# A fused attention and MLP block: the first residual is normalised by adding the negative mean on POOL

## What was changed

Steps 1 to 6: ACT sums up a copy scaled by -1/128, not 1/128, so that the sum is the negative mean; its square is the same as before. Steps 0 and 7: POOL makes the negative mean in an instruction of its own between the two that make the reciprocal standard deviation, once for each half step. The normalising instruction then adds this value and multiplies, where it subtracted the mean and multiplied.

```diff
-        mean_1 = sb("mean_1", [P, TILES])
+        negm_1 = sb("negm_1", [P, TILES])
...
+        negm = sb("negm", [P, ST])
...
-        def mean_of_residual(m, t):
+        def minus_mean(m, t):
             if m in XB:
-                return mean_1[:, ST * m + t:ST * m + t + 1]
-            return mv[:, t, 0:1]
+                return negm_1[:, ST * m + t:ST * m + t + 1]
+            return negm[:, t:t + 1]
...
-                nc.gpsimd.tensor_tensor(msq_1[:, lo:hi], mean_1[:, k], mean_1[:, k], ALU.mult).then_inc(b_moments, hi - lo)
+                nc.gpsimd.tensor_tensor(msq_1[:, lo:hi], negm_1[:, k], negm_1[:, k], ALU.mult).then_inc(b_moments, hi - lo)
...
                 nc.gpsimd.tensor_tensor(veps[:, lo:hi].unsqueeze(2), mv[:, lo:hi, 1:2], eps_sb[:, lo:hi].unsqueeze(2),
                                         ALU.add).then_inc(b_veps, hi - lo)
+                nc.gpsimd.tensor_scalar(negm[:, lo:hi].unsqueeze(2), mv[:, lo:hi, 0:1], -1.0, 0.0, ALU.mult, ALU.add)
                 pool.wait_ge(b_veps, done(m, hi))
...
-                    last = nc.gpsimd.tensor_scalar(xn2[:, t, :], x1_sb[:, ST * m + t, :], mean_of_residual(m, t),
-                                                   rstd[:, t:t + 1], ALU.subtract, ALU.mult)
+                    last = nc.gpsimd.tensor_scalar(xn2[:, t, :], x1_sb[:, ST * m + t, :], minus_mean(m, t),
+                                                   rstd[:, t:t + 1], ALU.add, ALU.mult)
...
-                    nc.scalar.activation(x_sb[:, t, :], x1_sb[:, t, :], ACT.Identity, scale=1.0 / DIM,
-                                         accum_out=mean_1[:, t:t + 1]).then_inc(b_sums, 1)
+                    nc.scalar.activation(x_sb[:, t, :], x1_sb[:, t, :], ACT.Identity, scale=-1.0 / DIM,
+                                         accum_out=negm_1[:, t:t + 1]).then_inc(b_sums, 1)
```

## What the kernel has to compute

```python
scale = t_emb @ w_scale
offset = t_emb @ w_offset
h = layer_norm(x) * scale + offset
q, k, v = h @ wq / sqrt(128), h @ wk, h @ wv     # 16 heads of 8
q, k = rotary_pos_emb(q), rotary_pos_emb(k)
y = softmax(q @ k.T) @ v                         # per sequence and head
x = x + y @ wo                                   # the first residual
h2 = layer_norm(x, mlp_ln_scale)                 # what the change touches
h2 = gelu(h2 @ w1) @ w2                          # 128 -> 512 -> 128
return x + h2
```

## The kernel as it stood

| what | value |
|---|---|
| median of three runs | 157.17 us |
| the profiled execution's own time | 157.05 us |
| span of its profile | 155.2 us |
| PE busy | 138.7 us (89%) |
| DVE busy | 121.2 us (78%) |
| ACT busy | 109.0 us (70%) |
| POOL busy | 117.3 us (76%) |
| granted TensorE clock | 1.00 over the whole span |

### Its profile

How to read it: one execution, slowest core, us unless ns; L and a number is a source line. 1 busy time by engine, 2 the same in 40 slices (tenths; PEclk the granted TensorE clock), 3 DMA queues, 4 the chain that set the end, 5 groups by cost and what they waited for, 6 DMA issues and landing times. The chain is left out here.

```text
span 155.2 us, 5747 instructions
## 1 busy us (share of the span) xinstructions
PE 138.7 (89%) x2148; PEld 101.3 (65%) x2148; DVE 121.2 (78%) x210; ACT 109.0 (70%) x327; POOL 117.3 (76%) x182
## 2 busy tenths in 40 slices
PE   6787898797988869999999999969996999999992
PEld 5655466635646665767585768566854886958992
DVE  6779899999999799999998779956999775344021
ACT  4992624996982999449889939954498848984530
POOL 8978989989859898968798799895689107861910
PEclk9999999999999999999999999999999999999999
DMA  4996112310114210024311100122001126011231
GB/s 133 267 276 169 46 47 71 101 26 0 42 48 112 54 44 4 0 70 111 81 38 30 47 4 0 36 57 57 17 25 29 37 76 177 0 37 39 70 101 36
DMA packets 17788, 10.14 MB, mean 65 GB/s; under 512 B 2528, under 2 KB 16864, under 8 KB 17760
## 3 DMA queue, kind: packets, MB, share of 16 engines
q1 hardware_dynamic: 16816, 9.18, 21.9%
q10 hardware_dynamic: 944, 0.59, 1.4%
HBM read 3.21 MB, written 2.10 MB: 34 GB/s over the span
## 5 line engine op out<-in xcount | busy, mean ns | idle before, releaser
L1169 PE MATMUL bank_o<-w_sb,gelu 128*128 128x128 f32 x256 | 33.4, 278 | 0.0
L1169 PEld LDWEIGHTS bank_o<-w_sb,gelu 128*128 128x128 f32 x256 | 31.0, 191 | 3.7 <-issue 3.2
L1159 PE MATMUL bank_s<-nT,w1s_sb 128*128 128x512 f32 (+1 forms) x80 | 31.7, 515 | 0.8 <-ACT nT L944 0.8
L950 ACT ACTIVATE gelu<-bank_s 128x512 f32<-128x512 f32 (+1 forms) x40 | 19.2, 511 | 8.4 <-PE bank_s L1159 6.6
L938 ACT ACTIVATE expd<-shifted 128x1024 f32<-128x1024 f32 x16 | 16.9, 1056 | 8.9 <-DVE shifted L420 8.9
L427 DVE STREAM_TRANSPOSE eT<-expd 128x1024 f32<-128x1024 f32 x16 | 19.6, 1232 | 2.1 <-ACT expd L938 2.1
L759 POOL TENSOR_TENSOR sin_qk<-swap_qk,rope_sb 128x512 f32<-128x512 f32 (+1 forms) x16 | 18.2, 1139 | 4.0 <-issue 3.0
L417 DVE TENSOR_REDUCE neg_max<-bank_s 128x32 f32<-128x1024 f32 x16 | 19.4, 1213 | 1.9 <-PE bank_s L1121 1.6
L420 DVE TENSOR_TENSOR shifted<-bank_s,neg_max 128x1024 f32<-128x1024 f32 x16 | 19.6, 1225 | 1.5
L787 POOL TENSOR_SCALAR xn<-x_sb,mean,rstd 128x128 f32<-128x128 f32 x24 | 18.8, 796 | 0.6
L1159 PEld LDWEIGHTS bank_s<-nT,w1s_sb 128*128 128x128 f32 x80 | 13.5, 190 | 7.6 <-issue 7.0
(11 more groups left out here) (88 smaller groups left out, 277.4 us busy)
## 6 DMA issues: line engine op xcount, KB each, us to landing
x_sb<-x_in SPq DMA_DIRECT2D x7, 256.0 KB, 5.4
v_diag<-v_pad SPq DMA_DIRECT2D x24, 72.0 KB, 2.1
block_out<-x_sb SPq DMA_DIRECT2D x6, 256.0 KB, 2.4
k_spread<-kT SPq DMA_DIRECT2D x40, 32.0 KB, 1.9
v_diag<-v_pad SPq DMA_DIRECT2D x16, 36.0 KB, 2.4
w_sb<-w_in SPq DMA_DIRECT2D x2, 256.0 KB, 4.3
block_out<-x_sb SPq DMA_DIRECT2D x4, 128.0 KB, 1.9
k_spread<-kT SPq DMA_DIRECT2D x24, 16.0 KB, 1.8
```

The lines of the kernel that those rows point to most:

```text
L950: nc.scalar.activation(gelu[m % 2][:, c, cols(lo, hi)], bank_s[:, c, cols(lo, hi)], ACT.Gelu_apprx_tanh).then_inc(b_g, hi - lo)
L1159: nc.tensor.matmul(bank_s[:, c, cols(lo, hi)], w1s_sb[:, P * c:P * (c + 1)], nT[:, cols(lo, hi)], start=True, stop=True).then_inc(b_h, hi ...
L1169: last = nc.tensor.matmul(bank_o[:, DIM * t:DIM * (t + 1)], gelu[m % 2][:, c, P * t:P * (t + 1)], w2_sb[:, c, :], start=(c == 0 and t == l ...
```

## On the chip

The kernel now needs 2.6% less time.

| | before | after |
|---|---|---|
| median | 157.34 us (4 runs, 157.1 to 157.6) | 153.26 us (4 runs, 152.98 to 153.54) |
| profiled execution's own time | 157.05 us | 153.22 us |
| span of its profile | 155.2 us | 151.4 us |
| PE, DVE, ACT, POOL busy | 138.7, 121.2, 109.0, 117.3 us | 139.2, 121.0, 108.8, 106.9 us |

The ratio is 0.9738, with a 95% interval of 0.9718 to 0.9758: 4.1 us faster. The forecast was 154.8 us with a range of 153.9 to 156.2, so the direction was right and the size too small.

A forecast was written before the change was run, and what follows sets the result against it. TensorE was taken to bound the kernel from 64 us on but for two waits for POOL, DVE being fuller before. Terms 0.3 + 1.2 + 1.2 - 0.3 = 2.4 us off 157.3 us gave 154.8 us, range 153.9 to 156.2.

The forecast's parts named there:

- The size per tile: POOL's normalising with add for subtract: 0.30 us off a tile, 1.2 us off a step of four, 9.5 us in all.
- The wait ahead of step 4's transposes: TensorE's 1.26 us wait for POOL's normalising at 103.28 us: POOL's 3.12 us become 1.9, taking nearly all of it.
- The wait ahead of step 5's transposes: TensorE's 1.40 us wait for POOL's normalising at 119.79 us: POOL's shortened 3.13 us give another 1.2 us.
- The other shortened steps give nothing.: Shortened normalising in steps other than 4 and 5 falls where TensorE is full and gives no gain.
- Before 64 us: Early part of the kernel, where DVE is the fuller engine: little to be had, perhaps 0.3 us.
- After 120 us: End of the kernel: TensorE is full and keeps the lead, but waits on ACT may give back some 0.3 us.
- The sum: Whole kernel: 2.4 us gained, to 154.8 us; faster by over 0.3% given 0.92, within 0.3% 0.05, slower 0.03.

## Looking back

### Why the forecast was right in direction and too small

**The cause of the gain.** The kernel went from 157.34 to 153.26 us because a tensor_scalar on POOL that subtracts takes 797 ns for 128x128 float32 and one that adds takes 448 ns. Changing that one word in the kernel before, with the old operands and nothing else, brought the instruction to 447 ns and the kernel to 154.1 us from 157.27 us. Its four executions took 152.78 to 154.90 us, those of the changed kernel 152.98 to 153.54 us. In the profiled one, of 154.83 us, a wait of 1.87 us for a DMA that the changed kernel does not have makes the difference. So the instruction's length needs nothing else of the change; the negative mean only makes the sum come out right.

**The size per tile.** This term of the sum was too small. The forecast took 499 ns for the adding form, 0.30 us off a tile and 1.2 us off a step of four. That 499 ns was the mean of 16 instructions, one of which took 1222 ns; their median was 450 ns. A block of four takes 1.74 us with add and 3.13 us with subtract, so a step gives 1.39 us. So the term was 0.2 us too small for each step on the path. POOL's busy time fell by 10.4 us, where 9.5 us was forecast. The Trainium skill, Perfetto Trace Analysis, section GPSIMD Engine Instruction, advises to time such instructions by the spacing of their starts rather than by their reported spans; here both agree, since the instruction behind a block of four starts 3.10 us after the block's start with subtract and 1.70 us with add, where the spans are 3.13 and 1.73 us.

**The wait ahead of step 4's transposes.** Forecast: nearly all of 1.26 us. TensorE's lead grew by 1.29 us there. Right.

**The wait ahead of step 5's transposes.** This is the step of the forecast that failed most. It said that the q and k products of step 7 follow step 4's transposes, that POOL's rotations start as much earlier, and that step 5's own normalising adds another 1.2 us. TensorE's lead grew by 2.02 us. The rotations of step 7 came 2.69 us earlier, where the lead behind step 4's wait was 1.85 us. Before the change they did not hang on TensorE: DVE, which makes their inputs, stood idle for 1.99 us because it wanted to overwrite the cosine products of step 6, which POOL had yet to read, and POOL was late since it came straight from the normalising of steps 3 and 4. The forecast read POOL as without idle time ahead of both waits. Ahead of step 5's normalising that was wrong: POOL stood idle for 1.68 us up to 107.49 us, and this idle time is the sign of the chain over DVE. With tiles of its own for step 7 and the old, slow subtraction, that wait went away, step 5's transposes came 1.03 us earlier and the kernel took 156.52 instead of 157.27 us. There DVE still waited 0.73 us for TensorE's products of step 7, so TensorE was the next limit at this place, and the forecast's path counts once the other is gone. The chain that ended last before ran from POOL to DVE and back to POOL, and a shorter step 3 counted in it too.

**"The other shortened steps give nothing."** Wrong for step 3, and by the rows, though no run shows it alone, also for step 2. Adding instead of subtracting in steps 4 and 5 alone gave 154.76 us, in steps 3, 4 and 5 154.01 us, against 157.27 us before. TensorE was full at the time of step 3, but POOL's queue behind it had no idle time up to the place where others waited, so step 3's 1.39 us were carried there. DVE could use 0.60 us of them: since the transposes of step 3 it started the cosine products of step 7 after 10.59 us with steps 4 and 5 and after 9.99 us with steps 3, 4 and 5 (12.09 us before).

**Before 64 us.** Forecast: perhaps 0.3 us. TensorE waited 0.57 us for the normalising of step 0's second half; with that wait gone the lead was 0.56 us at 93 us. With add everywhere but in steps 3, 4 and 5 the kernel took 156.68 us instead of 157.25 us, a gain of the same size. Step 0 alone does not bring it: with add in steps 0, 3, 4 and 5 the kernel took 153.92 us (0.9774 to 0.9823 of before), with add in steps 3, 4 and 5 154.01 us (0.9777 to 0.9815). The rows say that step 2 must be shortened as well; that is argued and not shown.

**After 120 us.** Forecast: some 0.3 us given back. The lead fell from 3.87 to 3.78 us, so 0.1 us. TensorE is the bound there, as forecast.

**The sum.** Forecast 0.3 + 1.2 + 1.2 - 0.3 = 2.4 us; read from the traces 0.56 + 1.29 + 2.02 - 0.09 = 3.78 us, and 3.83 us between the two profiled executions (157.05 and 153.22 us); between the medians it is 4.08 us. The measured 153.26 us lies 0.6 us below the range's lower end of 153.9 us. Of the 1.4 us missing between 2.4 and 3.8 us, 0.8 us lies at step 5, 0.3 us before 93 us, 0.2 us at the end and 0.1 us at step 4.

### What to carry to other kernels

Where a tensor_scalar on POOL subtracts a per-partition value and then multiplies, try the negative value and an addition; the sign can often be had free, in the scale of the instruction that makes the value. For the worth of a shorter instruction, do not look only at the waits that name it: follow its engine's queue forward as long as it has no idle time, and see which wait of any engine stands at its end. Idle time of the engine just behind such a stretch can be the sign that others waited for it first. Check a wait's named releaser against the times, since another may have ended last. And take the price of an instruction from its median, or from a block of several, never from a mean over a group that may hold an outlier.

### What the runs showed of the hardware

- On POOL the first operation of a two-operation tensor_scalar changed its length: 792 to 803 ns with subtract then multiply (the kernel before), 445 to 452 ns with add then multiply (the kernel with the one word changed and the kernel after), for 128x128 float32 in SBUF. The operands' origin made no difference of more than 3 ns between the medians. A tensor_scalar on two elements for each partition, with constants as operands (multiply, then add), takes 192 ns, so an element costs about 2.0 ns with add ((448 - 192) / 126) and 4.8 ns with subtract ((797 - 192) / 126), an estimate from these rows. The Trainium skill, GPSIMD Engine Reference, section Engine selection, calls one-input instructions on this engine roughly line-rate, in a row on elementwise add, multiply and maximum. The subtraction here cost an estimated 4.8 ns for an element against 2.0 ns with add, more than twice as much, so one rate for all one-input instructions does not fit these rows. Nor is every subtraction on POOL slow: as a tensor_tensor of 128x4 it took 199 ns (L739), a multiplication of the same shape 201 ns (L735), where 2.8 ns more for each of the four elements would be 11 ns. Why the tensor_scalar is slower with subtract no run here shows, nor whether it is so with subtract as the second operation.
- SP issues 16 DMAs into k_spread and then 8 into v_diag for step 7, about 0.7 us each, with some 0.1 us between the two groups. The 16 took 10.6 to 12.5 us in the profiles of these kernels. As TensorE comes earlier, it can run into the end of this queue: it waited 0.67 us with tiles of its own for step 7 and 1.87 us in one execution of the kernel with the one word changed, whose four executions spread from 152.78 to 154.90 us. In the kernel after it did not wait there. The timeline of SP's queue (start, us) in the kernel before:

```profile
109.16 11.56 SPq L270 DMA_DIRECT2D k_spread<-kT  x16
120.81 5.66 SPq L283 DMA_DIRECT2D v_diag<-v_pad  x8
```

in the kernel with the one word changed:

```profile
106.13 12.42 SPq L270 DMA_DIRECT2D k_spread<-kT  x16
118.65 5.91 SPq L283 DMA_DIRECT2D v_diag<-v_pad  x8
```

and in the kernel after:

```profile
106.45 11.32 SPq L271 DMA_DIRECT2D k_spread<-kT  x16
117.88 5.99 SPq L284 DMA_DIRECT2D v_diag<-v_pad  x8
```

With the single word changed, v_diag's DMAs are issued from 118.65 us, 0.77 us later than in the kernel after, though TensorE was 0.21 us further on. What sets the length of such an issue was not tried.
